# An expert layer's down products over 128 rows in place of pairs of 64, its weight loads cut in halves and put in order of need

## The chip, the cores and the metric

The kernel runs on all 8 cores of one Trainium2 chip. Each core holds 2 of the 16 images of the batch; the weights are the same on every core, and each core loads all of them for itself. The time is the device time of the slowest core, in microseconds (us), as the median over runs. Each core has a matrix engine (TensorE, PE), a vector engine (VectorE, DVE), ScalarE (ACT), GpSimd (POOL), and SyncE (SP), which here issues the loads; 16 DMA engines move the data.

## The reference, cut to what matters

The program embeds image patches, adds text tokens, runs one causal attention layer, and then a soft mixture of 64 experts with 16 slots each. The change is in the experts alone:

```python
Xs  = jnp.einsum('bmd,bmnp->bnpd', x, D)            # 64 experts x 16 slots, d = 192
hdn = _layernorm(Xs, ln_g[:, None, :], ln_b[:, None, :])
hdn = jnp.einsum('bnpd,ndh->bnph', hdn, w1) + b1    # up: 192 -> 384, own weights for each expert
hdn = jax.nn.gelu(hdn, approximate=False)
Ys  = jnp.einsum('bnph,nhd->bnpd', hdn, w2) + b2    # down: 384 -> 192
Y   = jnp.einsum('bsd,bms->bmd', Ys.reshape(bsz, n * p, d), C)
```

All of it is float32. w1 and w2 are 64 x 192 x 384 floats each, 18.9 MB apiece.

## The kernel before, in words

**Stages.** Patches, attention, then the dispatch (the logits, the softmaxes and the experts' inputs), then the expert stage, from about 191 us on in the profile. `dispatch_expert_phase` writes out the instructions of each engine by hand, in order; engines meet through semaphores. Nothing is scheduled by a planner.

**The expert stage** takes 8 experts at a time, in 8 rounds i = 0..7. `up(i)` (L1517) multiplies the slots of 8 experts by w1. Its matmuls use tiles of 64 rows x 32 columns of the array: the four column groups are four experts, the two row groups are two sets of them (k = 0, 1), so 8 matmuls run side by side. `gelu` (ACT, L1714) writes the two results to `hid`, 2 x 384 values. `turn(i, half)` (L1548) transposes `hid` in 6 pieces of 128 x 128, three for each half; DVE copies them to `hT` (L1856). `down(i)` (L1567) multiplies `hT` by w2, with 48 matmuls on tiles of 64 x 32: 6 steps t, 4 experts e, 2 row groups k. ACT and DVE take the results out as `ys` (L1722, L1860), and `combine(i)` (L1583) adds them, weighted, to the outputs. The order on PE is up(0), up(1), and then for each i: up(i+1), turn(i, 0), part of combine(i-1), turn(i, 1), the rest of combine(i-1), down(i); the last round has no up, and combine(7) ends the stage. A float32 matmul is two matmul records and two weight loads in the trace.

**The weight loads.** One load brings 4 experts' w1 or w2, 1152 KB: 128 partitions x 2 x 1152 floats, rows of 4608 bytes. w1 has loads j = 0..15 into 8 buffers, w2 the same into 7; round i needs loads 2i and 2i+1 of each. SP issues all of them, in a written order. `behind_landed` (L1988 to L1991) holds SP so that at most two loads are under way (one, in attention). Four loads of each kind are done in attention and three of each in the dispatch. The last 18 stand in the loop at the end of SP's program: after up(i) (`h_filled`) the w1 loads that reuse its buffers, after down(i-1) (`y_filled`) the w2 loads that reuse its. PE waits for a load's own semaphore (`w1_in`, `w2_in`) ahead of the first matmul that reads it.

Of the kernel before, what the change touches and what calls it, by code (L numbers as in the profile page):

```python
# [25 lines left out]
P = 128  # L26
D = 192
# [509 lines left out]
def attention_phase(nc, attn, hb, h2, phis, phi_in, phiT, sq, pn, tokens, lg0, late_in, weights):  # L537
# [4 lines left out]
    with ExitStack() as ctx:  # L542
# [682 lines left out]
        @block.sync  # L1225
        def _(sp):

            for dst, src in late_in:
                sp.dma_start(dst, src).then_inc(late_loaded, 16)
            for b in range(B):  # L1230
                sp.wait_ge(s_filled, S_AGAIN[b])
                for j in (2 * b, 2 * b + 1):
                    load_w1(sp, weights, j, 1)
                sp.wait_ge(s_filled, S_SCORED[b])
                for j in (2 * b, 2 * b + 1):
                    load_w2(sp, weights, j, 1)
            sp.wait_ge(late_loaded, 16 * len(late_in))


# [5 lines left out]
def dispatch_expert_phase(nc, xsT, hb, phis, gb_in, ident, lg, e1T, xs0, e2s, weights, tokens, ident2, sel, b1f, b2f, b1s, b2s, swap,  # L1245
# [3 lines left out]
    with ExitStack() as ctx:  # L1249
# [152 lines left out]
        def _(pe):  # L1402
# [120 lines left out]
            def up_bias(i):  # L1523

                if i == 0:
                    pe.wait_ge(split_ready, 4)
                    pe.wait_ge(sel_set, SELS)
                    pe.wait_ge(s_freed, RING + SN - 3)
                for k in range(2):
                    bias(hbank[k], b1s, 2 * i + k, HID)  # L1530
                if i == 0:
                    pe.wait_ge(x_first, 3)
                else:
                    pe.wait_ge(x_ready, 3 * i)
                for j in halves_in(i):
                    pe.wait_ge(weights.w1_in[j % RING1], 16 * (j // RING1 + 1))

            def turn(i, half):

                n = 2 * i + half  # L1540
                if half == 0:
                    pe.wait_ge(h_used, 2 * i + 2)
                if n == 0:
                    pe.wait_ge(s_freed, RING + SN - 2)
                if n >= 1:
                    pe.wait_ge(t_read, n)
                for t in range(DT):
                    mm = pe.transpose(tbank[:, t * P:t * P + P], hid[i % 2][:, :, DT * half + t:HID:HT2], ident[:])  # L1548
                mm.then_inc(t_filled, 1)

            def down(i):
# [5 lines left out]
                for k in range(2):  # L1557
                    bias(ybank[k], b2s, 2 * i + k, D)
                pe.wait_ge(t_read, 2 * i + 2)
                for j in halves_in(i):  # L1560
                    pe.wait_ge(weights.w2_in[j % RING2], 16 * (j // RING2 + 1))
                for t in range(HT2):
                    for e in range(GE):
                        w = weights.w2s[(2 * i + e // 2) % RING2]
                        for k in range(2):
                            r = slice(DB * k, DB * k + DB)
                            mm = pe.matmul(ybank[k][EC * e:EC * e + EC, 0:D], hT[r, t, EC * e:EC * e + EC],  # L1567
                                           w[r, e % 2, D * t:D * t + D], start=False, stop=(t == HT2 - 1),
                                           skip_group_check=True)
                mm.then_inc(y_filled, 1)  # L1570

            def combine(i, ts):
# [302 lines left out]
        def _(sp):  # L1875
# [13 lines left out]
            sp.wait_ge(s_filled, SN)  # L1889
            load_w1(sp, weights, EARLY + 2)  # L1890
            load_w2(sp, weights, EARLY + 2)
            for i in range(NPAIR):

                sp.wait_ge(h_filled, i + 1)
                for j in halves_in(i):
                    if j + RING1 < HALVES:
                        load_w1(sp, weights, j + RING1)

                if i == 0:
                    sp.wait_ge(v_filled, VN)  # L1900
                    sp.wait_ge(shifted, B * ST)
                    load_w1(sp, weights, RING1 - 1)

                if i >= 1:
                    sp.wait_ge(y_filled, i)
                    for j in halves_in(i - 1):
                        if j + RING2 < HALVES:
                            load_w2(sp, weights, j + RING2)
            for t in range(QT):
                store(sp, stored, 0, t)  # L1910

# [13 lines left out]
GE = 4  # L1925
# [12 lines left out]
class Weights:  # L1938
# [4 lines left out]


    def __init__(self, nc, ctx, w1, w2):
        self.w1, self.w2 = (x.rearrange("n a b -> (n a b)").rearrange("(j e r f) -> j r e f", e=2, r=P, f=WROW)
                            for x in (w1, w2))
        a = Alloc(nc, ctx, "wt")
        self.nc, self.landings = nc, []
        self.w1_in = [a.sem(f"w1_in{j}") for j in range(RING1)]  # L1950
        self.w2_in = [a.sem(f"w2_in{j}") for j in range(RING2)]
        self.w1s, self.w2s = [], []

    def slots_here(self, n):
# [26 lines left out]
                           ident2[:, n:n + PAIR_E - 1:2].unsqueeze(2).to_broadcast([P, GE, EC]))  # L1981


UNDER_WAY = 2


def behind_landed(eng, w, landed, value, under_way):

    if len(w.landings) >= under_way:
        eng.wait_ge(*w.landings[-under_way])  # L1990
    w.landings.append((landed, value))  # L1991


def load_w1(eng, w, j, under_way=UNDER_WAY):

    behind_landed(eng, w, w.w1_in[j % RING1], 16 * (j // RING1 + 1), under_way)
    eng.dma_start(w.w1s[j % RING1], w.w1[j]).then_inc(w.w1_in[j % RING1], 16)


def load_w2(eng, w, j, under_way=UNDER_WAY):  # L2000

    behind_landed(eng, w, w.w2_in[j % RING2], 16 * (j // RING2 + 1), under_way)
    eng.dma_start(w.w2s[j % RING2], w.w2[j]).then_inc(w.w2_in[j % RING2], 16)


def fusion_kernel(nc, i, out):
# [120 lines left out]
```

## Time and profile before

| | us |
|---|---|
| median of 3 runs | 286.23 (284.5 to 286.93) |
| the profiled execution, its own time | 285.29 |
| its span, the slowest core (core 4) | 283.8 |
| the other seven cores | 277.2 to 280.0 |

The span goes from the first instruction to the last of a core; the time holds about 1.5 us more. The other numbers on which the argument rests are rows, further down. The profile cuts the span in 40 slices of 7.1 us and shows for each engine the busy share in tenths. PEclk is the clock that TensorE was granted, in tenths of full speed. "DMA" is the mean busy share of the 16 DMA engines. A chain of waits is followed back from the last instruction: "issue" in it is time in which an engine waited for nothing that the profile shows.

### The profile page before, as it was taken

The page shows a single profiled execution, that of the slowest core. Times are in us where ns is not written, and L with a number is a line of the kernel's source. Part 1 is how long each engine was busy: PE and PEld are TensorE (multiplying, and loading weights), DVE is VectorE, ACT ScalarE, POOL GpSimd, SP SyncE. Part 2 cuts the span into 40 slices and gives each one's busy share as a digit, 9 for nine tenths or more (in the row PEclk, how much of TensorE's full clock was granted, in tenths as well). Part 3 has the DMA queues.
Part 4 walks back from the last instruction along what each step waited for, and adds up shares of the span by engine and source line. Part 5 has one row for each costly group of instructions (what it writes and reads, how often), then busy time and mean ns, then how long its engine had stood idle before and what let it go on. Part 6 is the DMA issues. An engine that isn't in the chain of part 4 may idle for free.

```text
span 283.8 us, 7098 instructions; the slowest of 8 cores (277.2 to 283.8 us)
## 1 busy us (share of the span) xinstructions
PE 252.3 (89%) x2692; PEld 191.7 (68%) x2695; DVE 133.8 (47%) x345; ACT 102.1 (36%) x224; POOL 52.1 (18%) x95
## 2 busy tenths in 40 slices
PE   7998989999989888899899899989787995979963
PEld 3678967867657677556896698975554771736762
DVE  6437426677586674225583448775220120112133
ACT  2303067641665615653346665552010110111100
POOL 7101110000017661000240001145130320200000
PEclk9999999999999999999999999999799999879998
DMA  6592012000445404545000444368999899999102
GB/s 131 91 183 88 1 33 53 0 0 2 164 173 175 161 0 143 192 169 167 2 0 0 168 168 161 121 236 270 341 291 328 295 322 320 304 286 359 51 2 72
DMA packets 14226, 42.75 MB, mean 151 GB/s; under 512 B 1301, under 2 KB 5930, under 8 KB 14194
## 3 DMA queue, kind: packets, MB, share of 16 engines
q1 hardware_dynamic: 13564, 41.90, 46.7%
q10 hardware_dynamic: 630, 0.40, 0.7%
q8 instruction: 22, 0.36, 0.5%
q14 instruction: 10, 0.08, 0.1%
HBM read 41.80 MB, written 0.50 MB: 149 GB/s over the span
## 4 chain that ended last, share of the span: by engine, by line
PE 40%; issue 5%; DVE 4%; ACT 1%; DVEq 0%; ACTq 0%
PE di_sbank L1567 7%; PE di_mbank L1517 6%; PE di_sbank L1483 6%; PE di_vbank L1583 4%; PE di_sbank L1548 3%; PE di_sbank L530 3%; PE di_sbank L1469 2%; PE di_sbank L1974 2%; DVE all_lg L1856 1%; PE di_sbank L1517 1%; PE di_vbank L1496 1%; PE di_mbank L1974 1%; PE di_mbank L1501 1%; PE di_sbank L1501 1%; PE di_sbank L1431 1%
## 5 line engine op out<-in xcount | busy, mean ns | idle before, releaser
L1102 DVE TENSOR_REDUCE at_mx<-at_vbank 128x1 f32<-128x326 f32 (+2 forms) x44 | 22.3, 555 | 8.5 <-PE at_vbank L722 8.4
L1860 DVE COPY_PREDICATED ys<-all_second,di_sbank 128x192 f32<-128x192 int32 x16 | 5.1, 372 | 36.4 <-ACT ys L1722 36.4
L1856 DVE COPY all_lg<-di_sbank 128x384 f32<-128x384 f32 x16 | 8.9, 557 | 26.9 <-PE di_sbank L1548 26.9
L1583 PE MATMUL di_vbank<-ys,e2s 128*128 128x193 f32 (+1 forms) x96 | 18.9, 336 | 2.7 <-DVE ys L1860 2.7
L1722 ACT COPY ys<-di_sbank 128x192 f32<-128x192 f32 x16 | 4.3, 323 | 46.9 <-PE di_sbank L1567 46.9
L1567 PE MATMUL di_sbank<-wt_w_slot,all_lg 64*32 64x192 f32 x480 | 15.5, 352 | 5.0 <-issue 4.2
L1583 PEld LDWEIGHTS di_vbank<-ys,e2s 128*128 128x128 f32 (+1 forms) x96 | 15.3, 183 | 3.7 <-issue 3.2
L958 ACT CAST at_qT<-at_sbank 128x384 fp32r<-128x384 f32 x24 | 10.5, 493 | 17.1 <-PE at_sbank L685 17.1
L1567 PEld LDWEIGHTS di_sbank<-wt_w_slot,all_lg 64*32 64x32 f32 x480 | 11.3, 113 | 6.7 <-issue 5.9
L1714 ACT ACTIVATE hid<-di_mbank 128x384 f32<-128x384 f32 x8 | 3.9, 490 | 27.7 <-PE di_sbank L1517 27.7
L1548 PEld LDWEIGHTS di_sbank<-all_ident,hid 128*128 128x128 f32 x48 | 7.9, 228 | 8.1 <-issue 8.0
L685 PE MATMUL at_sbank<-attn_identr,attn_stk 128*128 128x128 f32 x108 | 12.6, 256 | 0.1
L1517 PE MATMUL di_sbank<-wt_w_slot,di_xr 64*32 64x384 f32 x96 | 9.9, 512 | 3.1 <-issue 3.1
L384 PEld LDWEIGHTS pt_bank<-pt_wemb,pt_img 112*128 112x128 f32 (+1 forms) x64 | 12.3, 253 | 0.2
L384 PE MATMUL pt_bank<-pt_wemb,pt_img 112*128 112x192 f32 (+1 forms) x64 | 12.5, 353 | 0.0
L1548 PE MATMUL di_sbank<-all_ident,hid 128*128 128x128 f32 x48 | 10.5, 329 | 1.9 <-DVE all_lg L1856 1.9
L1785 DVE TENSOR_REDUCE di_nms<-di_sbank 128x1 f32<-128x325 f32 x16 | 7.8, 489 | 8.6 <-PE di_sbank L1431 8.5
L1655 ACT ACTIVATE late<-di_sbank,di_nms 128x325 f32<-128x325 f32 x16 | 8.5, 533 | 8.8 <-DVE e2s L1788 8.8
L685 PEld LDWEIGHTS at_sbank<-attn_identr,attn_stk 128*128 128x128 f32 x108 | 10.5, 141 | 1.6 <-issue 1.0
L675 PE MATMUL at_sbank<-attn_wa,all_ident 128*128 128x192 f32 x58 | 11.0, 334 | 0.3 <-ACT at_qT L958 0.3
L1367 POOL TENSOR_TENSOR di_srstd<-di_svar,di_half 128x4 f32<-128x4 f32 x4 | 4.1, 1030 | 39.1 <-DVE di_svar L1802 39.1
L1348 POOL TENSOR_TENSOR di_xr<-xsT 128x192 f32<-128x192 f32 x14 | 7.3, 542 | 19.8 <-PE di_sbank L1517 16.2
(303 smaller groups left out, 629.5 us busy)
## 6 DMA issues: line engine op xcount, KB each, us to landing
wt_w_slot<-in_L_ffn_w_dram SPq DMA_DIRECT2D x18, 1152.0 KB, 6.9
late<-in_L_ffn_w_dram SPq DMA_DIRECT2D x6, 1152.0 KB, 7.0
after_phi<-in_L_ffn_w_dram SPq DMA_DIRECT2D x4, 1152.0 KB, 7.7
all_lg<-in_L_ffn_w_dram SPq DMA_DIRECT2D x2, 1152.0 KB, 6.5
w1last<-in_L_ffn_w_dram SPq DMA_DIRECT2D x2, 1152.0 KB, 7.4
pt_img<-in_x_dram SPq DMA_DIRECT2D x6, 196.0 KB, 6.3
phi_in<-in_L_ffn_phi_dram SPq DMA_DIRECT2D x1, 768.0 KB, 8.1
pt_pw_a<-in_L_tok_proj_w_dram SPq DMA_DIRECT2D x1, 216.0 KB, 2.5
```

What stands on the lines that cost most here:

```text
L384: mm = pe.matmul(bank[u * 2 + t][0:r, 0:D], px, wemb[:, p, :], start=(p == 0), stop=(p == PWS - 1))
L530: mm = pe.matmul(o[:], x.bitcast(F32R), ph.bitcast(F32R), start=(j == 0), stop=(j == len(terms) - 1))
L675: pe.matmul(o[:, 0:D], ident[:], wa[:, 0, :], start=True, stop=True)
L685: mm = pe.transpose(o[:, t * P:t * P + P].bitcast(F32R), stk[u][:, t, first + 2 * p:first + 2 * p + 2, :].bitcast(F32R), identr[:].bitcast ...
L958: act.copy(dst[:, p, :].bitcast(F32R), o[:, 0:LP].bitcast(F32R)).then_inc(s_freed, 1)
L1102: dve.tensor_reduce(mx[u][:, t, h0:h0 + 2 * n - 1:2], o[:, 0:n * keys].rearrange("p (n k) -> p n k", n=n), AX.X, ALU.max).then_inc(v_freed, 1)
L1483: mm = pe.matmul(o[:, j * (D + 1):(j + 1) * (D + 1)], lg[u][0:r, t, st * P:st * P + P], xn[u][0:r, t, :], start=(t == 0), stop=(t == QT - 1))
L1517: mm = pe.matmul(hbank[k][EC * e:EC * e + EC, 0:HID], xsT[r, t, GE * i + e, 0:EC] if k == 0 else xr[i % 2][r, t, e, :], w[r, e % 2, HID * ...
L1548: mm = pe.transpose(tbank[:, t * P:t * P + P], hid[i % 2][:, :, DT * half + t:HID:HT2], ident[:])
L1567: mm = pe.matmul(ybank[k][EC * e:EC * e + EC, 0:D], hT[r, t, EC * e:EC * e + EC], w[r, e % 2, D * t:D * t + D], start=False, stop=(t == HT ...
L1583: mm = pe.matmul(cbank[t][0:r, b * (D + 1):(b + 1) * (D + 1)], e2s[b][:, i, t * P:t * P + r], ys[:, b, i % YS, :], start=(i == 0 and b == ...
L1856: dve.tensor_copy(hT[:, DT * half:DT * half + DT, :], tbank[:, 0:HID].rearrange("p (t c) -> p t c", t=DT)).then_inc(t_read, 1)
```

## The change

Four things, all in the expert stage and its loads:

- w2 is laid out so that an expert's 384 hidden values stand as 128 partitions x 3 (before: 64 partitions x 6, two experts one above the other). `down` then needs 24 matmuls on tiles of 128 rows x 32 columns, 3 steps for each of the two sets, in place of 48 on 64 x 32. `turn(i, half)` transposes one set at a time, and so waits for that set's gelu alone. A w2 row in memory is 2304 bytes; w1 keeps rows of 4608.
- Each load is issued as two halves of 576 KB (w1: one of its two blocks; w2: one of its two blocks, as two runs of 2304 bytes for each partition). Three halves may be under way (two, in attention).
- The last 18 loads stand in a list, `BESIDE_UP`, each with its own wait for its buffer.
- PE no longer waits for a buffer's semaphore. SP counts landed loads, in order, in one semaphore `landed`; it raises it when it comes to issue a later half, after its wait for the half three back.

```diff
-                for j in halves_in(i):
-                    pe.wait_ge(weights.w1_in[j % RING1], 16 * (j // RING1 + 1))
+                pe.wait_ge(weights.landed, in_order(1, halves_in(i)))
...
-                if half == 0:
-                    pe.wait_ge(h_used, 2 * i + 2)
+                pe.wait_ge(h_used, 2 * i + half + 1)
...
-                    mm = pe.transpose(tbank[:, t * P:t * P + P], hid[i % 2][:, :, DT * half + t:HID:HT2], ident[:])
+                    mm = pe.transpose(tbank[:, t * P:t * P + P], hid[i % 2][:, half, t:HID:DT], ident[:])
...
-                for j in halves_in(i):
-                    pe.wait_ge(weights.w2_in[j % RING2], 16 * (j // RING2 + 1))
-                for t in range(HT2):
-                    for e in range(GE):
-                        w = weights.w2s[(2 * i + e // 2) % RING2]
-                        for k in range(2):
-                            r = slice(DB * k, DB * k + DB)
-                            mm = pe.matmul(ybank[k][EC * e:EC * e + EC, 0:D], hT[r, t, EC * e:EC * e + EC],
-                                           w[r, e % 2, D * t:D * t + D], start=False, stop=(t == HT2 - 1),
-                                           skip_group_check=True)
+                pe.wait_ge(weights.landed, in_order(2, halves_in(i)))
+                for k in range(2):
+                    for t in range(DT):
+                        for e in range(GE):
+                            w = weights.w2s[(2 * i + e // 2) % RING2]
+                            c = WROW // 2 * k + D * t
+                            mm = pe.matmul(ybank[k][EC * e:EC * e + EC, 0:D], hT[:, DT * k + t, EC * e:EC * e + EC],
+                                           w[:, e % 2, c:c + D], start=False, stop=(t == DT - 1), skip_group_check=True)
...
+            for k, j in BESIDE_UP:
+                if k == 2:
+                    sp.wait_ge(y_filled, (j - RING2) // 2 + 1)
+                    load_w2(sp, weights, j)
+                elif j == RING1 - 1:
                     sp.wait_ge(v_filled, VN)
                     sp.wait_ge(shifted, B * ST)
-                    load_w1(sp, weights, RING1 - 1)
+                    load_w1(sp, weights, j)
+                else:
+                    sp.wait_ge(h_filled, (j - RING1) // 2 + 1)
+                    load_w1(sp, weights, j)
+            last_landed(sp, weights)
...
+        self.w1 = w1.rearrange("n a b -> (n a b)").rearrange("(j e r f) -> j r e f", e=2, r=P, f=WROW)
+        self.w2 = w2.rearrange("n a b -> (n a b)").rearrange("(j e k r f) -> j r e k f", e=2, k=2, r=P, f=WROW // 2)
...
-UNDER_WAY = 2
+PARTS, UNDER_WAY, IN_ATTENTION = 2, 3, 2
+FIRST_LOADS = [(1, 0), (1, 1), (2, 0), (2, 1), (1, 2), (1, 3), (2, 2), (2, 3)]
+IN_DISPATCH = [(k, j) for j in range(EARLY, EARLY + 3) for k in (1, 2)]
+BESIDE_UP = [(1, 8), (1, 9), (1, 7), (1, 10), (2, 7), (2, 8), (1, 11), (2, 9), (1, 12), (1, 13), (2, 10), (2, 11),
+             (1, 14), (1, 15), (2, 12), (2, 13), (2, 14), (2, 15)]
...
+def load(eng, w, k, j, under_way):
+    dst, src = (w.w1s[j % RING1], w.w1[j]) if k == 1 else (w.w2s[j % RING2], w.w2[j])
+    for q in range(PARTS):
+        behind_landed(eng, w)
+        part_landed(eng, w, w.started - under_way)
+        dst_q, src_q = dst[:, q, :], src[:, q]
+        if k == 2:
+            dst_q = dst_q.rearrange("r (k f) -> r k f", k=2)
+        eng.dma_start(dst_q, src_q).then_inc(w.part_in[w.started % (2 * PARTS)], 16)
+        w.started += 1
+
+def part_landed(eng, w, n):
+    if n >= 0:
+        eng.wait_ge(w.part_in[n % (2 * PARTS)], 16 * (n // (2 * PARTS) + 1))
+
+def behind_landed(eng, w):
+    n = w.started - UNDER_WAY
+    part_landed(eng, w, n)
+    if n >= 0 and n % PARTS == PARTS - 1:
+        eng.sem_inc(w.landed, 1)
```

PE, round 0, from the turn to the next up's bias (`hid` is the gelu's output, `all_lg` the tile that holds `hT`, `wt_w_slot` a w2 buffer). Before:

```order
L1548 MATMUL di_sbank<-all_ident,hid 128x128 [waits di_h_used,di_s_freed]
L1548 MATMUL di_sbank<-all_ident,hid 128x128 x2
L1548 MATMUL di_sbank<-all_ident,hid 128x128 [waits di_t_read]
L1567 MATMUL di_sbank<-wt_w_slot,all_lg 32x192 [waits di_t_read,wt_w2_in0,wt_w2_in1]
L1567 MATMUL di_sbank<-wt_w_slot,all_lg 32x192 x47
L1501 MATMUL di_mbank<-all_b1s,sel 128x384 [waits di_h_used]
```

and the same place now:

```order
L1546 MATMUL di_sbank<-all_ident,hid 128x128 [waits di_h_used,di_s_freed]
L1546 MATMUL di_sbank<-all_ident,hid 128x128 x2
L1546 MATMUL di_sbank<-all_ident,hid 128x128 [waits di_h_used,di_t_read]
L1564 MATMUL di_sbank<-wt_w_slot,all_lg 32x192 [waits di_t_read,wt_landed]
L1564 MATMUL di_sbank<-wt_w_slot,all_lg 32x192 x23
L1501 MATMUL di_mbank<-all_b1s,sel 128x384 [waits di_h_used]
```

The 48 matmuls of a down are 24, and they wait for SP's count in place of two landings.

SP, loads of the rounds 3 to 7, from the one that refills the first w1 buffer of round 2 (`after_phi`) on. Before:

```order
L1997 DMA after_phi<-in_L0_ffn_w1_dram 128x2x1152 [waits di_h_filled,wt_w2_in0]
L1997 DMA all_lg0<-in_L0_ffn_w1_dram 128x2x1152 [waits wt_w2_in1]
L2003 DMA wt_w2_slot2<-in_L0_ffn_w2_dram 128x2x1152 [waits di_y_filled,wt_w1_in4]
L2003 DMA wt_w2_slot3<-in_L0_ffn_w2_dram 128x2x1152 [waits wt_w1_in5]
L1997 DMA late<-in_L0_ffn_w1_dram 128x2x1152 [waits di_h_filled,wt_w2_in2]
L1997 DMA w1last<-in_L0_ffn_w1_dram 128x2x1152 [waits wt_w2_in3]
L2003 DMA after_phi<-in_L0_ffn_w2_dram 128x2x1152 [waits di_y_filled,wt_w1_in6]
```

and now, each load being two rows:

```order
L1998 DMA after_phi<-in_L0_ffn_w1_dram 128x1152 [waits di_h_filled,wt_part_in1]
L1998 DMA after_phi<-in_L0_ffn_w1_dram 128x1152 [waits wt_part_in2]
L1998 DMA all_lg0<-in_L0_ffn_w1_dram 128x1152 [waits di_h_filled,wt_part_in3]
L1998 DMA wt_w2_slot3<-in_L0_ffn_w2_dram 128x2x576 [waits di_y_filled,wt_part_in1]
L1998 DMA wt_w2_slot3<-in_L0_ffn_w2_dram 128x2x576 [waits wt_part_in2]
L1998 DMA after_phi<-in_L0_ffn_w2_dram 128x2x576 [waits di_y_filled,wt_part_in3]
L1998 DMA after_phi<-in_L0_ffn_w2_dram 128x2x576 [waits wt_part_in0]
L1998 DMA late<-in_L0_ffn_w1_dram 128x1152 [waits di_h_filled,wt_part_in1]
L1998 DMA late<-in_L0_ffn_w1_dram 128x1152 [waits wt_part_in2]
```

The w2 load into `after_phi` (j = 11, for round 5) stood behind the two w1 loads for round 7 (`late`, `w1last`), and now stands ahead of them.

## Rows read from the trace of the kernel before

**Rows 1.** The page of core 4, the slowest: span, then 40 slices.
```profile
span 283.8 us, 7098 instructions; the slowest of 8 cores (277.2 to 283.8 us)
...
PEclk9999999999999999999999999999799999879998
DMA  6592012000445404545000444368999899999102
```

**Rows 2.** All cores: span, mean granted clock (four of the eight).
```profile
core 1: 279.5 us, clock 0.994
core 2: 279.3 us, clock 0.994
...
core 4: 283.8 us, clock 0.977
core 5: 277.2 us, clock 0.991
```

**Rows 3.** Core 4, chain of waits in the expert stage: start us, us, what.
```profile
208.28 0.67 issue
...
213.37 2.10 PE di_sbank L1567 x92
215.47 2.09 issue
217.56 0.52 PE di_sbank L1567 x4
...
224.29 2.11 PE di_sbank L1567 x96
...
236.70 3.09 issue
...
247.69 2.13 issue
```

**Rows 4.** Core 4, stretches between those gaps, then one round: busy us (records), clock, DMA share, GB/s.
```profile
208.90:215.47 6.57, 6.37 (x122) 4.86 (x123) 1.11 (x2) 0.87 (x2) 1.82 (x3) 1.00 0.92 279
217.50:236.70 19.20, 18.83 (x369) 12.51 (x368) 4.16 (x10) 3.37 (x10) 5.22 (x12) 1.00 0.93 311
239.75:247.69 7.94, 7.89 (x124) 5.78 (x124) 1.11 (x2) 0.87 (x2) 1.83 (x3) 0.79 0.95 293
218.00:226.40 8.40, 8.24 (x169) 5.87 (x167) 1.76 (x4) 1.41 (x4) 2.35 (x5) 1.00 0.91 297
```

**Rows 5.** Core 4, DMA queues: packets, MB, share of 16 engines.
```profile
q1 hardware_dynamic: 13564, 41.90, 46.7%
...
q8 instruction: 22, 0.36, 0.5%
```

**Rows 6.** Core 2, the chain of waits, its last links: start us, us, what.
```profile
252.59 8.53 DMA late<-in_L_ffn_w_dram
261.12 0.02 issue
261.14 0.02 SPq L1990
261.15 0.03 issue
261.18 7.25 DMA wt_w_slot<-in_L_ffn_w_dram
268.43 0.14 issue
268.57 2.49 PE di_sbank L1567 x96
...
276.15 0.33 DVEq L1249
```

**Rows 7.** Core 4, stretches: 768-byte rows, the expert stage, and w1, w2 in the dispatch.
```profile
21.00:23.00 2.00, 1.18 (x7) 0.58 (x6) 1.58 (x4) 0.72 (x2) 0.20 (x1) 1.00 1.02 312
206.00:260.00 54.00, 45.40 (x830) 30.27 (x828) 8.79 (x20) 6.59 (x19) 9.49 (x21) 0.94 0.95 311
160.00:166.00 6.00, 6.00 (x49) 5.97 (x48) 3.86 (x6) 3.85 (x9) 0.00 (x0) 1.00 0.95 367
```

**Rows 8.** Core 4, PE in order of time: one attention product on tiles 128 x 32.
```profile
80.80 1.21 PE L782 MATMUL at_vbank<-attn_probs,attn_vaug 128*32 128x326 f32 x24
```

**Rows 9.** Core 4, line 782: duration ns min/median/max, first and last start, forms.
```profile
L782 PEld LDWEIGHTS at_vbank<-attn_probs,attn_vaug x72: 106/110/111, 80.8 to 124.8; 128*32 128x32 f32 x72
L782 PE MATMUL at_vbank<-attn_probs,attn_vaug x72: 222/331/463, 80.8 to 124.8; 128*32 128x326 f32 x24, 128*32 128x198 f32 x24, 128*32 128x70 f32 x24
```

**Rows 10.** Core 4, SP in order of time: two loads, one under way; w1's load 6.
```profile
73.16 6.29 SPq L1997 DMA_DIRECT2D wt_w_slot<-in_L_ffn_w_dram  x2
...
186.84 0.37 SPq L1997 DMA_DIRECT2D late<-in_L_ffn_w_dram  x1
```

**Rows 11.** Core 3, PE in order of time: a down of round 5, idle before in brackets.
```profile
252.34 0.45 PE L1567 MATMUL di_sbank<-wt_w_slot,all_lg 64*32 64x192 f32 x4 [3.60 <-DMA after_phi<-in_L_ffn_w_dram]
```

More of the change, by code:

```diff
@@ L1232, in _ @@
                 for j in (2 * b, 2 * b + 1):
-                    load_w1(sp, weights, j, 1)
+                    load_w1(sp, weights, j, IN_ATTENTION)
                 sp.wait_ge(s_filled, S_SCORED[b])
                 for j in (2 * b, 2 * b + 1):
-                    load_w2(sp, weights, j, 1)
+                    load_w2(sp, weights, j, IN_ATTENTION)
             sp.wait_ge(late_loaded, 16 * len(late_in))
@@ L1945, in __init__ @@
     def __init__(self, nc, ctx, w1, w2):
-        self.w1, self.w2 = (x.rearrange("n a b -> (n a b)").rearrange("(j e r f) -> j r e f", e=2, r=P, f=WROW)
-                            for x in (w1, w2))
+        self.w1 = w1.rearrange("n a b -> (n a b)").rearrange("(j e r f) -> j r e f", e=2, r=P, f=WROW)
+        self.w2 = w2.rearrange("n a b -> (n a b)").rearrange("(j e k r f) -> j r e k f", e=2, k=2, r=P, f=WROW // 2)
         a = Alloc(nc, ctx, "wt")
-        self.nc, self.landings = nc, []
-        self.w1_in = [a.sem(f"w1_in{j}") for j in range(RING1)]
-        self.w2_in = [a.sem(f"w2_in{j}") for j in range(RING2)]
+        self.nc, self.started = nc, 0
+        self.part_in = [a.sem(f"part_in{q}") for q in range(2 * PARTS)]
+        self.landed = a.sem("landed")
         self.w1s, self.w2s = [], []
@@ L1981, in select_group, with in_order, last_landed @@
                            ident2[:, n:n + PAIR_E - 1:2].unsqueeze(2).to_broadcast([P, GE, EC]))
-UNDER_WAY = 2
[L1987 to L1991, printed above, removed]
+PARTS, UNDER_WAY, IN_ATTENTION = 2, 3, 2
[3 more added lines that the diff above has]
+             (1, 14), (1, 15), (2, 12), (2, 13), (2, 14), (2, 15)]
+LOADS = FIRST_LOADS + IN_DISPATCH + BESIDE_UP
+def in_order(k, js):
+    return max(LOADS.index((k, j)) for j in js) + 1
+def load(eng, w, k, j, under_way):
+    assert LOADS[w.started // PARTS] == (k, j)
+    dst, src = (w.w1s[j % RING1], w.w1[j]) if k == 1 else (w.w2s[j % RING2], w.w2[j])
[15 more added lines that the diff above has]
+        eng.sem_inc(w.landed, 1)
+def last_landed(eng, w):
+    for _ in range(UNDER_WAY):
+        behind_landed(eng, w)
+        w.started += 1
 def load_w1(eng, w, j, under_way=UNDER_WAY):
-    behind_landed(eng, w, w.w1_in[j % RING1], 16 * (j // RING1 + 1), under_way)
-    eng.dma_start(w.w1s[j % RING1], w.w1[j]).then_inc(w.w1_in[j % RING1], 16)
+    load(eng, w, 1, j, under_way)
 def load_w2(eng, w, j, under_way=UNDER_WAY):
-    behind_landed(eng, w, w.w2_in[j % RING2], 16 * (j // RING2 + 1), under_way)
-    eng.dma_start(w.w2s[j % RING2], w.w2[j]).then_inc(w.w2_in[j % RING2], 16)
+    load(eng, w, 2, j, under_way)
 def fusion_kernel(nc, i, out):
```

11 lines of the change are left out of this document (removed).

## The prediction, as written before the result was known

> **What bounds the kernel now.** I read the page's slices first. In the last third the DMA row stands at 8 and 9 while PE's granted clock dips three times [rows 1]: two resources are nearly full there, so the stage must be taken apart core by core. Core 4 is 4.3 us behind the next of the cores shown, at the lowest clock [rows 2], so the time is core 4's, and what the kernel can win is limited by where the others stand.
>
> Core 4's chain of waits runs through PE. Four gaps in it carry no releaser: 0.67 + 2.09 + 3.09 + 2.13 = 8.0 us [rows 3]. They can't be waits for weights: those come before the first matmul of a down, and the second gap splits one down into 92 records and 4. Between these gaps PE and its weight loader work off 245 records, then 737 = 3 x 246, then 248 [rows 4]. The queue of kind "instruction" brought 22 packets and 0.36 MB [rows 5], 16.4 KB each; a packet for each 246 records would be 67 bytes a record. So I read the gaps as PE at the end of a block of its own code, waiting for the next one, on DMA engines that are 92 to 95% busy with weights [rows 4].
>
> Core 2 has another bound. Its chain comes back from the end through one weight load after another, and at last a landing at 268.43 releases its last down, 2.49 us; the chain ends at 276.5 [rows 6]. Its span is 279.3, core 1's 279.5 [rows 2]. So behind core 4's code gaps stands the weight stream, about 4 us earlier.
>
> **The change, part by part.**
>
> *Down.* 48 matmuls of two records on eight tiles are 96 / 8 = 12 steps; 24 on four tiles are 48 / 4 = 12 steps. A step moves 192 columns twice, 384 / 2.4 GHz = 0.16 us, so 1.92 us either way; the row says 2.11 [rows 3]. That tiles of 128 x 32 keep this pace shows in attention: 24 records, 8 each of 326, 198 and 70 columns, on four tiles take 1.21 us [rows 8, 9], where their columns alone take 2 x 2 x 594 / 2.4 = 0.99 us. What is over, 0.22 us, is what is over in a down (0.19). I count 0 for it.
>
> The Trainium skill says against this ("TensorE: Matmul & The Clock Gate", Part 3, The mechanism) that a weight load overlaps running matmuls only where its row group is another one; tiles of 128 rows have one row group only. The loads of rows 9, 110 ns each, would then stand between the steps, and rows 8 leave no room for them: the trace of before speaks against the rule. It is a rival below.
>
> *Code.* A down issues 96 records fewer with its weight loads. A round has 336 records in 8.4 us [rows 4], then 240; a block of 246 lasted 6.4 us (19.20 / 3) and will last about 8.6. What the next block's code needed from the start of a block until PE went on was 6.57 + 2.09 = 8.7, 6.4 + 3.1 = 9.5 and, at a lower clock, 7.94 + 2.13 = 10.1 us [rows 3, 4]. With 8.6 us of cover, 0.1, 0.9 and 1.5 us are left at worst and nothing at best. Core 4 wins 5.5 to 8.0 us, and some 1.7 us more where a gap brings a lower clock (0.79 over 7.94 us [rows 4]). Its span falls from 283.8 to 274 to 278.3: no longer the bound.
>
> *Turn and its wait.* Turn(i, 0) waits for one gelu in place of two; up(i+1) stands ahead of it on PE and covers both. 0.
>
> *Rows of 2304 bytes.* From 186.84 us on [rows 10] the stream holds 20 loads, 10 of them w2: 10 x 256 / 16 = 160 more packets for each DMA engine. A packet of 4608 bytes costs 0.95 x 16 x 4608 / 311 = 225 ns; one of 768 bytes (phi's rows of 192 floats) 1.02 x 16 x 768 / 312 = 40 ns [rows 7]. The line through both has a fixed part of 3 ns a packet: 0.5 us, which I take, since 2304 lies between its ends. Lower end 0; a gain is excluded, the bytes are the same. Upper end: the fastest stretch gives 191 ns for 4608 bytes (0.95, 367 GB/s [rows 7]); if that were movement alone, 768 bytes would move in 32 ns and 8 ns be fixed: 1.3 us.
>
> *Halves, three under way.* When the oldest part lands, 1152 KB are still under way, as before: 1.18 MB / 311 GB/s = 3.8 us of work. A lone load takes 6.29 - 0.37 (the issue) = 5.9 us until the next is issued [rows 10], 3.2 to 3.8 of it movement at the two rates of rows 7; so 2.1 to 2.7 us must be covered, and are. Cost 0; if loaded memory adds over a microsecond to the 2.7, the engines run dry a little at each half. The gain is bounded too: 5% of the 54 us are idle [rows 7], 2.7 us.
>
> The Trainium skill says ("DMA: Bandwidth & Descriptors", Bandwidth) to batch transfers to at least 1 MiB, since each has a fixed cost of about 2 us. By it 18 more transfers one after another would add an estimated 36 us. No row here shows it for overlapped loads.
>
> *Order by need.* On core 3, down(5) waited 3.60 us for the w2 load that stood behind two w1 loads of round 7 [rows 11]. That wait goes; what is late next there is the end of the stream, which no order shortens. 0 on the cores that bound.
>
> *SP's count.* PE learns of a landing through SP: 0.06 us from landing to SP's next issue [rows 6]. It lies on the path once, at the last down: 0.1 us. Behind SP's new waits only later loads are queued, and the outputs' stores, which come 10 us later. A load is announced when SP comes to the load two places on; each buffer wait in between is for an up or a down that PE has done a round before the announced load is needed, so nobody waits for it.
>
> *Earlier stages.* Halves in attention: those loads land long before round 0. 0.
>
> **Sum.** The slowest core is then core 1 or 2: 279.5 + 0.5 + 0.1 = 280.1 us of span. The profiled execution's time is 285.29 for a span of 283.8, so 281.6: 3.7 us less. The median of the runs shown is 286.23, 0.9 above that execution; less 3.7 this is **282.5 us**.
>
> **Rivals.**
> 1. *Code stays late by the same amount for each block.* Then only the number of blocks falls, by 240 / 336: 8.0 us become 5.7, core 4 ends at 281.5, the median at 284.0. For it: a landing of code must get through the same full queues. Against: the gaps are what is left over when cover runs out, and they are missing at other block ends.
> 2. *The stream pays more than I took*: 1.3 us for short rows and about 1 for a queue that runs dry between halves, 1.8 over my sum: 284.3. For it: everything hangs on a stream that is 95% busy. Against: rows 7.
> 3. *Slower: a packet has a price of its own when eight cores pull.* If the excess of a packet's 225 ns over pure movement is paid for each packet and not for each byte, 160 more of them cost 160 x that. It decides at 45 ns: 7.2 us, in place of 0.5, gives 289.2. At 55 ns: 8.8 us, **290.8**. For it: 225 less 191 is 34 ns that the busiest stretch adds, whatever their nature. Against: 768-byte packets took 40 ns whole.
> 4. *Weight loads exposed in a down* (the rule on row groups; the rest of this is from rows): 12 steps x 0.110 us x 8 downs = 10.6 us. Core 4 would end at 275.8 + 10.6 = 286.4, the median be 288.8.
> 5. *The count comes late*, so that the new wait takes the place of the old: a round of 8.4 us lost once is about 291. The order speaks against it.
>
> **How the numbers follow.** A measurement of this kernel can tell about 1% from no change, 2.9 us: below 283.4 is faster, above 289.1 slower. My forecast has 0.58; rivals 1 and 2 have 0.15 and 0.13, rival 4 0.03, all within 1%; rivals 3 and 5 have 0.09 and 0.02, slower. So faster 0.58, same 0.31, slower 0.11. The forecast's own range is 279.1 (the 2.7 us of idle DMA won, and 0.7 for the scatter of the runs) to 283.4. The range that should hold the time takes in rivals 1 and 2 with the upper costs, up to 287.0; rivals 3 to 5, 0.14, are left out.
>
> **What will show it.** Right: no gap inside a down or an up in core 4's chain, or gaps under 1 us; fewer packets on the instruction queue (22 less 3, since 8 x 96 = 768 records are three blocks); a down still at 2.1 us; the chain of the slowest core through weight loads up to a last landing near 268.5; all spans between 274 and 281. Wrong: gaps of 2 us in the middle of a group; a last landing after 271 (rows or halves cost more) or before 265 (the stream was not the bound); a down of 3 us; an idle PE in front of a down while its loads have landed. The forecast also falls if in other executions another core than 1 or 2 has the latest stream.

## The result, and the profile after

The changed kernel is not faster. It takes 286.81 us (median of 20 runs, 285.19 to 290.31) against 285.64 us before on the same chip: a ratio of 1.0083, with a 95% interval of 1.0061 to 1.0105. By the bound of 1% that is no change, by its interval a little slower. The ratios here and below leave out the slower executions, in which as a rule the cores of a die had a lower clock. The forecast was 282.5 us. The profiled execution took 285.74 us.

The page of core 7, now the slowest (span, slices of 7.1 us, two of the DMA queues):

```profile
span 284.2 us, 6486 instructions; the slowest of 8 cores (280.8 to 284.2 us)
...
PEclk9999999999999999999999999999999999795998
DMA  5494002000375502736000383379989988988922
GB/s 115 82 172 120 3 15 69 2 0 2 89 245 168 170 0 71 255 126 219 2 0 0 89 245 98 119 226 294 300 257 311 300 261 252 318 276 270 309 85 71
...
q1 hardware_dynamic: 18172, 41.90, 49.1%
...
q8 instruction: 19, 0.31, 0.4%
```

The instruction queue brings 19 packets in place of 22 [rows 5], as foreseen. What was not foreseen stands in the slices: before, the DMA row ran at 9, with a single 8, to the 37th slice [rows 1]; now 8s and 9s alternate, and the loads run a slice longer.

All cores, span and granted clock (four of the eight):

```profile
core 1: 281.9 us, clock 0.985
core 2: 283.7 us, clock 0.981
...
core 4: 282.3 us, clock 0.980
...
core 7: 284.2 us, clock 0.979
```

Before, one core stood out by 3.8 us over the next of all eight (280.0 us). Core 4 has become 1.5 us shorter; the others have grown to it, cores 1 and 2 by 2.4 and 4.4 us. Something common to all cores now binds.

What PE of core 7 waits for from 206 to 280 us (line, releaser: us in total, times, longest):

```profile
PE di_mbank L1517 <- SPq L2013: 9.5, 2, 5.9
PE di_vbank L1579 <- DVE ys L1856: 2.6, 2, 1.6
PE di_sbank L1564 <- SPq L2013: 2.6, 2, 1.7
PE di_sbank L1546 <- DVE all_lg L1852: 0.9, 6, 0.2
```

"issue", the mark of the code gaps [rows 3], is gone from this list, and on no core is there a gap inside an up or a down. In its place PE waits 12.1 us for SP's count, that is for weights: 9.5 us ahead of an up, 2.6 us ahead of a down. The chain of waits of the same core tells how it ends (start us, us, what; short links left out):

```profile
223.19 6.32 DMA wt_w_slot<-in_L_ffn_w_dram
...
249.48 6.96 DMA w1last<-in_L_ffn_w_dram
...
256.57 5.05 DMA late<-in_L_ffn_w_dram
...
261.80 6.14 DMA wt_w_slot<-in_L_ffn_w_dram
...
268.07 5.31 DMA wt_w_slot<-in_L_ffn_w_dram
...
273.45 0.14 issue
273.59 2.19 PE di_sbank L1564 x48
...
280.87 0.33 DVEq L1249
```

It is core 2's chain of before [rows 6], load after load to the last down, but the last landing came at 268.43 there and comes at 273.4 here. A link is one half of 576 KB (0.59 MB), from its issue to its landing, and three are under way at any time. From 223.19 to 273.4 there are eight links, 6.3 us each with SP's part: 3 x 0.59 MB in 6.3 us is 281 GB/s. The stretches agree (core 4, then core 7, each 206 to 260 us: busy us and records of PE, PEld, DVE, ACT, POOL; clock, DMA share, GB/s):

```profile
206.00:260.00 54.00, 43.33 (x606) 28.44 (x598) 8.78 (x20) 7.07 (x20) 9.39 (x20) 0.91 0.88 283
```

```profile
206.00:260.00 54.00, 42.87 (x599) 28.00 (x591) 8.78 (x20) 7.08 (x20) 9.40 (x20) 0.92 0.88 277
```

Core 4 had 0.95 and 311 GB/s in the same stretch [rows 7]. Over the eight cores the mean fell from 315 to 289 GB/s; at 289, the 17 MB of 54 us take 4.9 us longer than at 315. So the code gaps are gone and the weight stream has become slower by about what they had cost.

SP's limit is what holds the stream back. What SP waits for on core 7, from 206 to 275 us:

```profile
SPq L2005 <- DMA wt_w_slot<-in_L_ffn_w_dram: 27.0, 17, 3.7
SPq L2005 <- DMA late<-in_L_ffn_w_dram: 7.5, 6, 1.7
SPq L2005 <- DMA w1last<-in_L_ffn_w_dram: 6.6, 4, 3.0
SPq L2005 <- DMA after_phi<-in_L_ffn_w_dram: 5.6, 4, 2.8
SPq L2005 <- DMA all_lg<-in_L_ffn_w_dram: 3.1, 2, 1.9
```

All 49.8 us are spent at the limit of three under way, none for a buffer. The DMA engines are idle 12% of the stretch from 206 to 260 us while SP has a load that it may not issue. The limit has become tighter, too: two whole loads are up to 2304 KB under way, three halves up to 1728 KB. What is left when the oldest part lands is the same, 1152 KB, and the prediction looked at that alone.

### The profile page after: what moved, and what is told of

Read it like the earlier page. It is cut to its first block and busy times, and to the rows that moved or that the text cites. A ratio compares the mean times of both kernels' runs of the same rounds, so it can differ in the third digit from the quotient of the medians.

```text
span 284.2 us, 6486 instructions; the slowest of 8 cores (280.8 to 284.2 us)
## 1 busy us (share of the span) xinstructions
PE 249.0 (88%) x2311; PEld 187.5 (66%) x2311; DVE 133.8 (47%) x345; ACT 102.2 (36%) x224; POOL 52.1 (18%) x95
## 5 line engine op out<-in xcount | busy, mean ns | idle before, releaser
L1579 PE MATMUL di_vbank<-ys,e2s 128*128 128x193 f32 (+1 forms) x96 | 18.3, 329 | 2.6 <-DVE ys L1856 2.6
L1579 PEld LDWEIGHTS di_vbank<-ys,e2s 128*128 128x128 f32 (+1 forms) x96 | 14.5, 175 | 3.7 <-issue 3.2
L1564 PE MATMUL di_sbank<-wt_w_slot,all_lg 128*32 128x192 f32 x240 | 12.9, 328 | 3.3 <-SPq L2013 2.6
L1546 PEld LDWEIGHTS di_sbank<-all_ident,hid 128*128 128x128 f32 x48 | 6.9, 202 | 8.7 <-issue 8.7
L1564 PEld LDWEIGHTS di_sbank<-wt_w_slot,all_lg 128*32 128x32 f32 x240 | 9.3, 110 | 4.7 <-issue 3.7
L1546 PE MATMUL di_sbank<-all_ident,hid 128*128 128x128 f32 x48 | 9.4, 305 | 2.1 <-DVE all_lg L1852 2.1
L1517 PE MATMUL di_mbank<-late,xsT 64*32 64x384 f32 x24 | 6.1, 653 | 5.9 <-SPq L2013 5.9
L722 PE MATMUL at_vbank<-at_kT,at_qT 48*128 48x326 f32 (+2 forms) x72 | 10.2, 344 | 0.0
```

The lines of the kernel that those rows point to most:

```text
L722: mm = pe.matmul(o[:, j * keys:(j + 1) * keys], qT[u][r:r + MROW, h // 2, t * P:t * P + P].bitcast(F32R), kT[u][r:r + MROW, h // 2, 0:keys ...
L1546: mm = pe.transpose(tbank[:, t * P:t * P + P], hid[i % 2][:, half, t:HID:DT], ident[:])
L1564: mm = pe.matmul(ybank[k][EC * e:EC * e + EC, 0:D], hT[:, DT * k + t, EC * e:EC * e + EC], w[:, e % 2, c:c + D], start=False, stop=(t == D ...
L1579: mm = pe.matmul(cbank[t][0:r, b * (D + 1):(b + 1) * (D + 1)], e2s[b][:, i, t * P:t * P + r], ys[:, b, i % YS, :], start=(i == 0 and b == ...
```

## The experiments

Why does the stream lose 26 GB/s? Four theories, named A to D in the expectations:

- **A, room.** What counts is how much is under way. Engines that are ahead of the others run dry before the next issue takes effect; one half more would fill them.
- **B, pieces.** Each transfer costs a fixed time, whatever is under way; whole loads cure it, more halves under way don't.
- **C, short rows or SP's count.** The 2304-byte rows or the new announcement cost it.
- **D** (from the second set on): a dry spell of about 0.17 us at each landing that leaves 1152 KB under way, so that the loss grows with the number of pieces as long as that remainder is the same.

All ratios are to the kernel before, run on the same chip; the sets ran on different chips, so ratios are compared and not microseconds, unless two kernels ran in one set.

**One part at a time.** The down over 128 rows, with w2's new layout and the new turn, on the loads of before:

```diff
 (before)
+ the down, the turn and the w2 layout of the change
+    eng.dma_start(w.w2s[j % RING2].rearrange("r e (k f) -> r e k f", k=2), w.w2[j]).then_inc(w.w2_in[j % RING2], 16)
```

> The kernel before with the 128-row down alone (rows of 2304 bytes with it): old order of the loads, whole loads, two under way, PE waits for the loads' own semaphores. Theories A and B: the gaps inside a down or an up are gone on every core, the stream ends as before, 282 to 284.5 us. Theory C: if the short rows cost, 286 to 287.5; if SP's count costs, 282 to 284.5.

Measured: 282.67 us, ratio 0.9905 (0.9871 to 0.994). No code gap is left on any core, and the last landings are at 264.8 to 269.6 us (before: 263.7 to 268.6). Its slowest core, 7, ends as core 2 did before:

```profile
252.61 8.89 DMA late<-in_L_ffn_w_dram
...
261.56 8.00 DMA wt_w_slot<-in_L_ffn_w_dram
...
269.70 2.19 PE di_sbank L1566 x48
```

This is the picture of the forecast: code gaps gone, the stream nearly as before (309 GB/s in the mean of the cores, 315 before), the stream's end binding. The gain is 0.95%, 2.7 us of the 3.7 that were forecast. It has the short rows, so they alone do not make the change slow; what they cost is taken up below.

And the other part alone, the change's loads under the old down:

```diff
 (the change)
- the down, the turn and the w2 layout of the change
+ those of before: 48 matmuls on tiles of 64 x 32, w2 in rows of 4608 bytes
```

> The changed loads (halves, three under way, order by need, SP's count) with the down over pairs of 64 rows of the kernel before, so rows of 4608 bytes. Theories A and B: the stream is as slow as in the change (share 0.88 to 0.95, last landings 269 to 273) and the gaps for code are back, 287 to 291 us. Theory C with the short rows as cause: last landings at or before 268, 284 to 287 us.

Measured: 286.05 us, 1.0035 (0.9997 to 1.0073). Core 4:

```profile
206.00:260.00 54.00, 49.09 (x881) 32.80 (x866) 9.91 (x22) 7.94 (x22) 9.40 (x20) 0.97 0.92 305
```

The time is below the 287 to 291 us of A and B and within C's range, but the stream is as A and B have it: slow without any short row (300 GB/s in the mean of the cores, share 0.91, last landings 267.6 to 272.2). So most of the stream's loss comes from the loads. The code gaps are back, 0.6 to 2 us each; in all they are 2.8 to 4.7 us on a core, less than A and B took.

**The loads taken apart, the rest as in the change.** Whole loads, two under way, still in order of need and with SP's count:

```diff
-PARTS, UNDER_WAY, IN_ATTENTION = 2, 3, 2
+PARTS, UNDER_WAY, IN_ATTENTION = 1, 2, 1
-        dst_q, src_q = dst[:, q, :], src[:, q]
+        dst_q, src_q = dst, src
-            dst_q = dst_q.rearrange("r (k f) -> r k f", k=2)
+            dst_q = dst_q.rearrange("r e (k f) -> r e k f", k=2)
```

> The changed kernel with loads in one piece, two under way (one in attention), as before; the 128-row down, the rows of 2304 bytes, the order by need and SP's count stay. Theories A and B: 282 to 284 us, last landings at or before 268.5, DMA share 0.95 or more. Theory C: 285.5 to 287.5.

Measured: 282.14 us, 0.9933 (0.9896 to 0.9969); 304 GB/s in the mean of the cores. Its slowest core, 4:

```profile
206.00:260.00 54.00, 44.08 (x635) 28.76 (x620) 8.95 (x21) 7.42 (x21) 9.39 (x20) 0.94 0.94 297
```

Against the change this is 1.5%, 4.3 us: the price of the halves as they were made. In time it equals the run with the old order and the old waits (282.67, on the same chip), so order and SP's count neither cost nor bring anything that intervals of 0.4% show. C is out as the main cause.

Four halves under way:

```diff
-PARTS, UNDER_WAY, IN_ATTENTION = 2, 3, 2
+PARTS, UNDER_WAY, IN_ATTENTION = 2, 4, 2
```

> The changed kernel with four halves under way in place of three, the same bytes as two whole loads; nothing else. Theory A (depth: with three halves the engines that are ahead run dry): DMA share between 206 and 260 us back from 0.88-0.95 to 0.95-0.98, last landings at or before 268, time 281.5 to 283.5 us, no gap inside a group on PE. Theory B (pieces: each transfer costs the engines a fixed gap, and there are twice as many): share and time stay, 285.5 to 287.5. Theory C (short rows, or the way over SP's count): as B, 285.5 to 287.5.

Measured: 278.8 us, 0.9776 (0.9723 to 0.983), better than either kernel and than A's 281.5 to 283.5. Its slowest core, 7: span, stretch, and the chain of waits:

```profile
core 7: 277.6 us, clock 0.992
```

```profile
206.00:260.00 54.00, 46.48 (x657) 31.06 (x638) 10.35 (x24) 7.94 (x22) 9.40 (x20) 0.97 0.98 313
```

```profile
245.20 7.84 DMA w1last<-in_L_ffn_w_dram
...
253.22 7.29 DMA late<-in_L_ffn_w_dram
...
260.72 2.19 PE di_sbank L1564 x48
...
267.20 2.13 PE di_sbank L1564 x48
```

A half takes longer, 7.3 us in the mean of the cores in place of 5.9, but four share that time, and the core with the lowest rate has 313 GB/s (mean 323). The chain leaves the loads at 260.72 and ends on PE. The same pieces, one more under way: B is out as the cause of the loss. No code gap returns although the queues are full.

**More and fewer under way.** Two halves (576 KB left at each landing) and six (2880 KB), each with as many semaphores as that needs:

```diff
-PARTS, UNDER_WAY, IN_ATTENTION = 2, 3, 2
+PARTS, UNDER_WAY, IN_ATTENTION = 2, 2, 2      # the other kernel: 2, 6, 2
```

> Halves, two under way (one load), also beside the experts. Theory A: 0.75 loads under way on average, share 0.65 to 0.78, last landings 277 to 287, 289 to 299 us. Theory D: 576 KB left at a landing, 1.9 us of cover against a latency of 2.1 to 2.7, so 0.4 to 1 us dry per landing of a half: share 0.70 to 0.80. The two agree here; the run is the low end of the series.

> Halves, six under way (three loads) in place of three. Theory A: the share is already 1.0 with four, so nothing more to win: 278 to 280 us, last landings 263 to 266.5. If code waits for its turn behind the weights under way, gaps inside a down or an up come back: 1 to 3 us each on PE, 279 to 282 us.

Measured: 307.89 us, 1.0844 (1.0703 to 1.0986), slower than the 289 to 299 that were expected, and 279.21 us, 0.9834 (0.9772 to 0.9896), as A had it, without a code gap. Core 4 with two halves:

```profile
206.00:260.00 54.00, 40.12 (x514) 24.71 (x499) 7.57 (x17) 6.52 (x18) 9.40 (x20) 0.87 0.72 223
```

In the mean of the eight cores it is 229 GB/s with two halves, 289 with three, 323 with four and 328 with six, at a share of 1.00. The curve is steep below four halves and flat above.

**Is it the room, or the number of pieces?** Quarters of 288 KB (half of one block, rows of 2304 bytes for w1 too), five under way: the same 1152 KB left at a landing as in the change, twice as many landings.

```diff
-PARTS, UNDER_WAY, IN_ATTENTION = 2, 3, 2
+PARTS, UNDER_WAY, IN_ATTENTION = 4, 5, 4
```

> Loads in quarters of 288 KB (all rows 2304 bytes), five under way: 1152 KB are left when one lands, as with three halves and with two whole loads, but there are twice as many landings as with halves. Theory A (room: engines that are ahead run dry; what counts is how much is under way on average, here 1.125 loads against 1.25 and 1.5): DMA share between 206 and 260 us 0.87 to 0.90, 286 to 289 us. Theory D (each landing that leaves 1152 KB under way costs the engines the same dry spell, about 0.17 us, so that it doubles with the number of pieces): share 0.80 to 0.84, 290 to 295 us.

Measured: 290.05 us, 1.0216 (1.0089 to 1.0343). Core 4:

```profile
206.00:260.00 54.00, 42.57 (x590) 28.34 (x574) 9.42 (x22) 7.07 (x20) 9.39 (x20) 0.94 0.92 275
```

No theory got this wholly right. The time is above A's 286 to 289 and within D's bounds; the DMA share, 0.93 in the mean, is above both (0.87 to 0.90 and 0.80 to 0.84), and the mean rate, 286 GB/s, is close to the change's 289. From whole loads to halves the rate falls by 15 GB/s, from halves to quarters by 4. So D's fixed spell per landing is wrong; A has the direction right and the sizes not. There are two runs only, and the interval is wide. The section below takes this up.

Whole loads, three under way (2304 KB left at a landing):

```diff
-PARTS, UNDER_WAY, IN_ATTENTION = 2, 3, 2
+PARTS, UNDER_WAY, IN_ATTENTION = 1, 3, 1
```

> Whole loads of 1152 KB, three under way, with the 128-row down: twice the room of the change's three halves, in the pieces of the kernel before. Theory A (room): GB/s between 206 and 260 us as with four halves, 320 to 330, last landings 263 to 267, 278 to 280 us. Theory B (it is the cut in pieces that matters, finer ones being smoother): 300 to 315 GB/s, 281 to 283 us.

Measured: 280.52 us, 0.9753 (0.9713 to 0.9793); 323 GB/s, share 1.00. The rate is A's, the time between the two theories' ranges in microseconds, on a chip where the kernel before was slower too (286.93 us against 285.69). With room enough, whole loads do what halves do; at these sizes the size of the pieces makes no difference that shows.

**Is the down still needed when the stream is full?** The old down with four halves under way:

```diff
 (the change's loads under the old down, as above)
-PARTS, UNDER_WAY, IN_ATTENTION = 2, 3, 2
+PARTS, UNDER_WAY, IN_ATTENTION = 2, 4, 2
```

> Four halves under way with the down over pairs of 64 rows (rows of 4608 bytes), so with the long code of before. Share 0.98 or more, last landings 263 to 266. The code gaps come back, 4 to 8 us on a core, and bind now that the stream ends early: 280 to 283 us, 1 to 4 us over the same loads with the 128-row down (278.8). If the code gaps cost nothing any more, 278 to 279.

Measured: 286.52 us, 1.0087 (1.0028 to 1.0146), above the 280 to 283 that were expected, though the stream is the fastest of all (330 GB/s in the mean, last landings 261.6 to 264.6). Core 7, the chain of waits:

```profile
212.96 2.10 PE di_sbank L1565 x95
215.06 3.66 issue
...
246.44 2.10 PE di_sbank L1565 x92
248.54 2.03 issue
250.56 0.52 PE di_sbank L1565 x4
```

The code gaps are back on every core, 6.3 to 8.1 us in all (PE's waits on "issue" in its ups and downs, 205 to 262 us). Before, the same sum was 1.7 to 8.0 us by core: 8.0 on core 4 [rows 3], 4.8 to 6.0 on cores 0, 6 and 7, and less on the other four, whose chains ran through the loads. With the change's loads alone it was 2.8 to 4.7. Means of 3.8, 4.8 and 7.2 us thus stand beside streams of 300, 315 and 330 GB/s: the fuller the queues, the later the code. The two cures need each other (the columns are from three sets):

| ratio to the kernel before | two whole loads | three halves | four halves |
|---|---|---|---|
| down over pairs of 64 | 1 | 1.0035 | 1.0087 |
| down over 128 rows | 0.9905 (old order), 0.9933 | 1.0083 | 0.9776 |

**What the order is worth.** Four halves, the last loads in before's order; and, separately, four halves with up(7) moved on PE behind the turn of round 6:

```diff
-BESIDE_UP = [(1, 8), (1, 9), (1, 7), (1, 10), (2, 7), (2, 8), (1, 11), (2, 9), (1, 12), (1, 13), (2, 10), (2, 11),
-             (1, 14), (1, 15), (2, 12), (2, 13), (2, 14), (2, 15)]
+BESIDE_UP = [(1, 8), (1, 9), (1, 7), (1, 10), (1, 11), (2, 7), (2, 8), (1, 12), (1, 13), (2, 9), (2, 10),
+             (1, 14), (1, 15), (2, 11), (2, 12), (2, 13), (2, 14), (2, 15)]
```

> Four halves under way, 128-row down, with the loads in the order of the kernel before. If the order by need is worth anything with a full stream: 280 to 282 us, down(5) waits 3 us or more for a w2 load. If not: 278 to 280, the wait moves from up(7) to down(5).

```diff
-                if i + 1 < NPAIR:
+                late = i == NPAIR - 2
+                if i + 1 < NPAIR and not late:
...
+                if late:
+                    up(i + 1, (0, 1, 2))
```

> Four halves under way as in the first run, and up(7) placed behind turn(6) and combine(5) on PE, so that these run while it waits for its w1 loads (3.4 to 5.3 us of wait there in the first run). If PE's chain binds after that wait: 2 to 3 us less, 276 to 277.5. If the stream's last landing binds: 278 to 279.

Measured: 281.47 us, 0.9795 (0.9767 to 0.9824), and 281.57 us, 0.9803 (0.9753 to 0.9853): intervals that overlap that of four halves as they were. The first time lies where the order was to be worth something, the second in neither range; but this chip's kernel before took 286.93 us, so the ratios count. PE of core 3 in order of time, the wait in brackets, with before's order and then by need:

```profile
252.83 0.36 PE L1564 MATMUL di_sbank<-wt_w_slot,all_lg 128*32 128x192 f32 x2 [4.69 <-SPq L2013]
```

```profile
251.05 0.82 PE L1517 MATMUL di_mbank<-late,xsT 64*32 64x384 f32 x1 [4.83 <-SPq L2013]
```

By need, down(5) hardly waits on this core (0.6 us), and up(7) waits as long. Core 3 is one of the two where the waits are about equal. On the eight cores down(5) waits 4.7 to 7.0 us with before's order, and by need up(7) waits 3.4 to 5.3 and starts at 249.7 to 253.2 us in place of 254.2 to 257.2; the spans are 274.9 to 277.6 in place of 276.8 to 279.8. So an order moves a wait from one consumer to the next, and in these two executions it also shortened it. Whether that is worth time with a full stream stays open: the ratios differ by 0.2% with intervals of 0.3 to 0.5%, and four halves in the two orders did not run on one chip.

## Why three halves were too few

The forecast took 1152 KB under way as 3.8 us of work for every engine. But a load is spread over 16 DMA engines, and the trace has the moment at which each of them was done with its share. SP's wait ends with the last. From 206 to 260 us the last engine is done 1.0 to 1.3 us behind the middle one in the kernels that leave up to 1152 KB (1.09 us before, 1.31 us in the change), and 1.3 to 2.0 us in those that leave more. An engine ahead of the others has worked off that much more of what is left, when SP is at last allowed to issue.

And an issue takes effect late. Core 4 of before, stretches after the lone load that is issued at 73.16 us [rows 10]:

```profile
73.20:75.20 2.00, 2.00 (x16) 1.16 (x14) 0.64 (x2) 0.95 (x4) 0.43 (x2) 1.00 0.44 62
75.20:78.50 3.30, 2.83 (x21) 1.68 (x18) 1.99 (x6) 2.47 (x6) 0.40 (x2) 1.00 0.81 323
```

In the first 2 us 62 GB/s move, then 323. At the 328 GB/s of six halves its 1.18 MB are 3.6 us of the 5.9; 2.3 us are not movement. The Trainium skill gives every transfer a roughly fixed 2 us, most of it at the end, until the last byte is confirmed ("SBUF — State Buffer", The DMA setup-cost knee). These rows agree in the size and not in the place: the slow stretch is the first 2 us after the issue.

The same picture stands in the change's expert stage, where loads overlap. Core 7 around the landings at 256.45, 257.89 and 259.31:

```profile
250.50:254.50 4.00, 1.71 (x33) 1.06 (x22) 0.64 (x2) 0.54 (x2) 0.00 (x0) 1.00 0.96 361
254.50:256.00 1.50, 0.00 (x0) 0.00 (x0) 0.00 (x0) 0.00 (x0) 0.00 (x0) 0.65 0.62 154
...
257.50:259.50 2.00, 1.40 (x24) 0.66 (x32) 0.00 (x0) 0.00 (x0) 0.00 (x0) 0.50 0.62 93
259.50:263.50 4.00, 3.85 (x48) 1.72 (x33) 0.56 (x1) 0.87 (x2) 0.00 (x0) 0.72 1.00 366
```

The half that SP waits for is done on 15 engines by 254.81 and on the last at 256.45. SP issues the next at 256.57. The newest half in the queues is done on its first engine at 257.12 and on the middle one at 257.83, and by the lone load's 2.3 us what was issued at 256.57 is to move from about 258.9 on. In between little moves: 93 GB/s. The full stretches beside it run at over 360.

This can be counted for each kernel: for every load and engine, the time from the engine's end of it to 2.3 us after the next issue, where that is positive, summed over the stretch and divided by 16. Beside it stands what the rate says, 54 us x (1 - rate / 328):

| | left under way, KB | landings | idle, counted, us | lost by the rate, us |
|---|---|---|---|---|
| two halves | 576 | 21 | 16.8 | 16.3 |
| before | 1152 | 14 | 2.0 | 2.2 |
| 128-row down alone | 1152 | 14 | 1.8 | 3.1 |
| two whole loads | 1152 | 14 | 2.3 | 3.9 |
| the change's loads alone | 1152 | 27 | 4.2 | 4.7 |
| **the change** | 1152 | 27 | 4.4 | 6.4 |
| quarters, five | 1152 | 52 | 5.1 | 7.0 |
| four halves | 1728 | 30 | 0.3 | 0.8 |
| four halves, old down | 1728 | 30 | 0.2 | -0.3 |
| three whole loads | 2304 | 14 | 0.0 | 0.8 |
| six halves | 2880 | 29 | 0.0 | 0 |

The count gives the order of the eleven, but for neighbours whose losses lie within about a microsecond, and over half of every loss above 1 us. With 1152 KB left, whole loads pay 0.13 to 0.16 us a landing and halves 0.16, with twice as many landings; quarters pay 0.10, with four times as many. With 1728 KB or more a landing costs 0.01 us or less, however many there are. The rows of 2304 bytes may stand in what is left over: kernels that have them lose 1 to 2 us more than counted while 1152 KB are left, and under 1 us when more is; no run takes the rows alone.

The 2.3 us were taken from a lone load and the count was made after the runs, so it is an explanation that fits eleven kernels, not one that was forecast. Its size hangs on that figure: at 2.1 us the change counts 3.0 us, at 2.7 it counts 8.6. From two whole loads to the change the count grows by 2.1 us, the loss by the rate by 2.5 and the last landing of the slowest core by 2.7 (270.7 to 273.4), the time by 4.3 with an interval that begins at about 3; the stretch ends at 260 us and the stream does not. A simpler rule does as well: the rates also follow what is under way on average (0.75, 1.125, 1.25, 1.5, 1.75, 2.5 and 2.75 loads give 229, 286, 289, 304, 323, 323 and 328 GB/s with the new down). No run tells the two apart. Why one engine is now and then over a microsecond behind the other fifteen stays open: the landings in the trace do not name the engines.

## Why the prediction was wrong, point by point

- **Down, cost 0: right.** 2.19 us on core 7, 2.11 before [rows 3]. The rule of rival 4 (the Trainium skill, "TensorE: Matmul & The Clock Gate", Part 3) is not borne out here: on tiles with one row group 12 exposed loads of 0.110 us would have made it 3.4.
- **Code: right.** Three packets fewer and no gap inside a group. Rival 1 falls. The estimate that a block's cover of 8.6 us is about enough held even with six halves under way.
- **Turn and its wait, SP's count, 0 and 0.1 us: nothing against them.** No wait for a gelu stands in PE's list, and runs with and without SP's count are alike (0.9933 and 0.9905). The turn was not changed by itself.
- **Rows of 2304 bytes, 0.5 us (0 to 1.3): the right size, perhaps too low.** With full queues 323 to 328 GB/s with them and 330 without: 0.3 to 1.2 us of 54. With 1152 KB left, kernels with them lose 0.9 us (309 against 315 GB/s, whole loads) and 1.7 us (289 against 300, halves) more by the rate; down and turn differ there too. Rival 3's 7 us are excluded.
- **Halves, three under way, "Cost 0": the step that failed.** "2.1 to 2.7 us must be covered, and are" compared the start of a load with the mean work left, 3.8 us. Engines that are 1.3 us ahead when the last one lands have 2.5 us of work against a start of 2.3: no margin, at twice as many landings. It cost 4.3 us (whole loads against halves). Rival 2 named the mechanism, "a queue that runs dry between halves", and gave it about 1 us, where the count grows by 2.1 and the time by 4.3; why the cover fell short is argued from the landings, and that more under way cures it is shown. The bound on the gain, 2.7 us of idle DMA, held: under the old down a full stream wins 2.5 us of the stretch (330 against 315 GB/s).
- **Order by need: price right, but the wait did not go.** The price of 0 stands with whole loads (0.9933 and 0.9905). Down(5) still waits on all eight cores of the change, 0.9 to 4.2 us; before it did on cores 1 to 3, 0.4 to 3.6 us. The end of the stream is late, as foreseen (down(7) waits 1.0 to 2.8 us), and so is up(7), by 3.1 to 6.3 us, which the prediction did not name. Core 4, down(5):

```profile
248.12 0.54 PE L1564 MATMUL di_sbank<-wt_w_slot,all_lg 128*32 128x192 f32 x2 [4.24 <-SPq L2013]
```

- **The signs named.** "A last landing after 271 (rows or halves cost more)" is what came on five cores, 269.9 to 273.4 by cores in the change; "all spans between 274 and 281" did not.

When the halves are left out, the kernel takes 282.14 us (with order and count) and 282.67 (without). That is near 282.5, but the kernel before took 285.69 on that chip and 286.23 in the three runs from which the forecast started: of the 3.7 us forecast, the ratios give 1.9 and 2.7. The rest of the miss, 1.0 to 1.8 us, lies in terms that no run separates. That the result still lies inside the wide range is luck: it went the other way. The 287.0 at its upper end is not worked out, either; rivals 1 and 2 with the upper costs add 1.5 and 1.8 us, and with 0.7 for scatter come to 286.5.

The prediction quoted the rule to batch transfers to 1 MiB (the Trainium skill, "DMA: Bandwidth & Descriptors", Bandwidth) and said that no row showed it for overlapped loads. The runs speak against it for such loads: at the same 2304 KB under way, halves of 576 KB reach 323 GB/s (four) and whole loads of 1152 KB 304 (two). More is left in the queues when a half lands, 1728 KB in place of 1152.

## What to carry to other kernels

Cutting loads in halves and allowing three of them lowered what was under way; four halves, the same total as two whole loads, were faster than both. With the same amount left at a landing, smaller pieces only make more moments at which some engine may be idle. Set the depth from what is left when the slowest engine has landed: it must cover the start of the next load and the lead of the fastest engines. Here 1.8 MB were enough at 323 GB/s, and 1.2 were not. And where two bounds stand side by side, look for what the change does to the second: the down won 1% with the loads of before, 3% with a full stream (0.9776 against 1.0087), and nothing with a slower one.

## What the runs showed of the hardware that was not expected

- The engines' own code comes over the DMA engines too, in a queue of its own (q8 in the page), and comes later when weights fill them: with the old down, a stream of 330 GB/s in place of 315 raised the code gaps from 4.8 to 7.2 us in the mean of the cores. With the new down, whose blocks last about 8.6 us by the prediction's estimate, no gap stands inside an up or a down at 328 GB/s.
- A rate against what is under way, on one core with eight pulling: 229 GB/s with two halves, 289 with three, 323 with four, 328 with six.
- A PE that waits for weights pays again. In the change PE of core 7 stands idle for 5.9 us ahead of up(7); its clock falls meanwhile (0.65 in the stretch from 254.5), up(7) starts at 0.50, the lower of the two levels (1.2 GHz), and the next four microseconds have 0.72.
